# A state-space scan in four passes over pairs of channel chunks, with the decay in PSUM

## The edit

The scan runs in four passes instead of two: a pass is a pair of chunks (PAIR = 2) and one token half, with 16 states x 2 = 32 units. `y` then holds two chunks (four PSUM banks), and `decay` moves from a ring of four in SBUF to two slots of two PSUM banks each. `fed` and `state` stay rings of four. Each row of B and C is used by two units at a time and is loaded twice, once for each pair of chunks: 64 loads each of B and C instead of 32. A VectorE loop body still takes two rows, now four units instead of eight.

```diff
--- before.py
+++ after.py
@@ -438,58 +438,64 @@
             decay_ready, input_ready = k.sem("mamba_decay_ready"), k.sem("mamba_input_ready")
             state_ready, out_ready, summed = k.sem("mamba_state_ready"), k.sem("mamba_out_ready"), k.sem("mamba_summed")
             y_ready, y_done = k.sem("mamba_y_ready"), k.sem("mamba_y_done")
-            QH = NST * DIC
+            PAIR, RING = 2, 4
+            UNITS = NST * PAIR
+            passes = [(c0, hh) for c0 in range(0, DIC, PAIR) for hh in range(2)]
             with ExitStack() as c2:
                 b_all = k.sb(c2, "mamba_b_all", [P, 2, HW])
                 c_all = k.sb(c2, "mamba_c_all", [P, 2, HW])
-                decay = k.sb(c2, "mamba_decay", [P, DIC, HW])
                 fed = g.xn[:].rearrange("p h (s t) -> p (h s) t", t=HW)
-                state = k.sb(c2, "mamba_state", [P, DIC, HW])
+                state = k.sb(c2, "mamba_state", [P, RING, HW])
                 read = k.sb(c2, "mamba_read", [P, 2, HW])
                 skip_diag = k.sb(c2, "mamba_skip_diag", [P, DIC, P])
-                y = k.ps(c2, "mamba_y", [P, DIC, 2, 512])
+                y = k.ps(c2, "mamba_y", [P, PAIR, 2, 512])
+                decay = k.ps(c2, "mamba_decay", [P, 2, 1024])
                 block = c2.enter_context(nc.Block())
-                by_batch = [decay[:, c].rearrange("p (b l) -> p b l", l=L) for c in range(DIC)]
-                def load(sp, n, s):
-                    sp.dma_start(b_all[:, s], b_dram[ds(n, 1), :].partition_broadcast(P)).then_inc(b_loaded[s], 16)
-                    sp.dma_start(c_all[:, s], c_dram[ds(n, 1), :].partition_broadcast(P)).then_inc(c_loaded[s], 16)
+                by_batch = [decay[:, s, 0:HW].rearrange("p (b l) -> p b l", l=L) for s in range(2)]
+                def load(sp, row, s):
+                    sp.dma_start(b_all[:, s], b_dram[ds(row, 1), :].partition_broadcast(P)).then_inc(b_loaded[s], 16)
+                    sp.dma_start(c_all[:, s], c_dram[ds(row, 1), :].partition_broadcast(P)).then_inc(c_loaded[s], 16)
                 @block.sync
                 def _(sp):
                     for s in range(2):
                         load(sp, s, s)
-                    with loop(sp, 2 * NST - 2, 2) as n:
-                        for s in range(2):
-                            sp.wait_ge(out_ready, 2 + DIC * (n + s + 1))
-                            after_wait(sp, g)
-                            load(sp, n + s + 2, s)
+                    for again in range(2):
+                        before = 2 * NST * again
+                        with loop(sp, 2 * NST - 2, 2) as n:
+                            for s in range(2):
+                                sp.wait_ge(out_ready, 2 + PAIR * (before + n + s + 1))
+                                after_wait(sp, g)
+                                load(sp, n + s + 2, s)
+                        if again == 0:
+                            for s in range(2):
+                                sp.wait_ge(out_ready, 2 + PAIR * (2 * NST - 2 + s + 1))
+                                load(sp, s, s)
                 @block.scalar
                 def _(act):
-                    for hh in range(2):
+                    for p, (c0, hh) in enumerate(passes):
                         tok = slice(hh * HW, (hh + 1) * HW)
                         with loop(act, NST, 2) as n:
                             for s in range(2):
-                                for c in range(DIC):
-                                    act.wait_ge(state_ready, hh * QH + DIC * (n + s) + c + 1)
-                                    src = dt[:, c, tok].rearrange("p (b l) -> p b l", l=L)
-                                    act.activation(by_batch[c][:, :, 1:], src[:, :, 1:], ACT.Exp, scale=a_neg[:, c, ds(n + s, 1)]).then_inc(decay_ready, 1)
+                                for c in range(PAIR):
+                                    act.wait_ge(state_ready, p * UNITS + PAIR * (n + s) + c + RING - 1)
+                                    src = dt[:, c0 + c, tok].rearrange("p (b l) -> p b l", l=L)
+                                    act.activation(by_batch[c][:, :, 1:], src[:, :, 1:], ACT.Exp, scale=a_neg[:, c0 + c, ds(n + s, 1)]).then_inc(decay_ready, 1)
                 @block.gpsimd
                 def _(pool):
-                    for hh in range(2):
+                    for p, (c0, hh) in enumerate(passes):
                         tok = slice(hh * HW, (hh + 1) * HW)
                         with loop(pool, NST, 2) as n:
                             for s in range(2):
-                                pool.wait_ge(b_loaded[s], 8 * NST * hh + 8 * n + 16)
-                                for c in range(DIC):
-                                    pool.wait_ge(state_ready, hh * QH + DIC * (n + s) + c + 1)
-                                    pool.tensor_tensor(fed[:, c], u[:, c, tok], b_all[:, s], ALU.mult).then_inc(input_ready, 1)
+                                pool.wait_ge(b_loaded[s], 8 * NST * p + 8 * n + 16)
+                                for c in range(PAIR):
+                                    pool.wait_ge(state_ready, p * UNITS + PAIR * (n + s) + c + 1)
+                                    pool.tensor_tensor(fed[:, PAIR * s + c], u[:, c0 + c, tok], b_all[:, s], ALU.mult).then_inc(input_ready, 1)
                 @block.vector
                 def _(dve):
@@ -497,58 +503,57 @@
                         diag = dve.tensor_scalar(skip_diag[:, c], g.ident[:], skip[:, c:c + 1], None, ALU.mult)
                     diag.then_inc(skip_ready, 1)
-                    for c in range(DIC):
-                        zeros = dve.memset(by_batch[c][:, :, 0:1], 0.0)
-                    zeros.then_inc(state_ready, DIC)
+                    for s in range(2):
+                        zeros = dve.memset(by_batch[s][:, :, 0:1], 0.0)
+                    zeros.then_inc(state_ready, RING)
                     dve.memset(read[:, :, 0:1], 0.0).then_inc(out_ready, 2)
-                    for hh in range(2):
-                        tok = slice(hh * HW, (hh + 1) * HW)
+                    for p, (c0, hh) in enumerate(passes):
                         with loop(dve, NST, 2) as n:
-                            q0 = hh * QH + DIC * n
+                            q0 = p * UNITS + PAIR * n
                             def scan(q):
                                 dve.wait_ge(decay_ready, q0 + q + 1)
                                 dve.wait_ge(input_ready, q0 + q + 1)
                                 dve.wait_ge(out_ready, q0 + q)
-                                dve.tensor_tensor_scan(state[:, q % DIC], decay[:, q % DIC], fed[:, q % DIC], 0.0, ALU.mult, ALU.add).then_inc(state_ready, 1)
+                                dve.tensor_tensor_scan(state[:, q % RING], decay[:, q % 2, 0:HW], fed[:, q % RING], 0.0, ALU.mult, ALU.add).then_inc(state_ready, 1)
                             def read_out(q):
-                                if q % DIC == 0:
-                                    dve.wait_ge(c_loaded[q // DIC], 8 * NST * hh + 8 * n + 16)
-                                dve.wait_ge(state_ready, q0 + q + DIC + 1)
+                                if q % PAIR == 0:
+                                    dve.wait_ge(c_loaded[q // PAIR], 8 * NST * p + 8 * n + 16)
+                                dve.wait_ge(state_ready, q0 + q + RING + 1)
                                 dve.wait_ge(summed, q0 + q + 1)
-                                dve.tensor_tensor(read[:, q % 2], state[:, q % DIC], c_all[:, q // DIC], ALU.mult).then_inc(out_ready, 1)
+                                dve.tensor_tensor(read[:, q % 2], state[:, q % RING], c_all[:, q // PAIR], ALU.mult).then_inc(out_ready, 1)
                             scan(0)
-                            for q in range(1, 2 * DIC):
+                            for q in range(1, 2 * PAIR):
                                 scan(q)
                                 read_out(q - 1)
-                            read_out(2 * DIC - 1)
-                        dve.wait_ge(y_ready, hh + 1)
-                        for c in range(DIC):
+                            read_out(2 * PAIR - 1)
+                        dve.wait_ge(y_ready, p + 1)
+                        for c in range(PAIR):
                             for w in range(2):
                                 part = slice(hh * HW + w * CW, hh * HW + (w + 1) * CW)
-                                dve.tensor_tensor(xs[:, c, part], y[:, c, w, 0:CW], gate[:, c, part], ALU.mult).then_inc(y_done, 1)
+                                dve.tensor_tensor(xs[:, c0 + c, part], y[:, c, w, 0:CW], gate[:, c0 + c, part], ALU.mult).then_inc(y_done, 1)
                 @block.tensor
                 def _(pe):
                     pe.wait_ge(skip_ready, 1)
-                    for hh in range(2):
-                        if hh:
-                            pe.wait_ge(y_done, 2 * DIC * hh)
-                        for c in range(DIC):
+                    for p, (c0, hh) in enumerate(passes):
```

(13 more changed lines are left out.)

## The program it belongs to

```python
def step(h, inp):
    x_t, dt_t, B_t, C_t = inp
    A_bar = jnp.exp(dt_t[..., None] * A)
    h = A_bar * h + dt_t[..., None] * B_t[:, None, :] * x_t[..., None]
    y_t = jnp.einsum('bdn,bn->bd', h, C_t)
    return (h, y_t)
h0 = jnp.zeros((Bsz, D_INNER, D_STATE), xc.dtype)
_, ys = jax.lax.scan(step, h0, xs)
y = jnp.moveaxis(ys, 0, 1) + xc * D
y = y * jax.nn.silu(z)
```

## Baseline

| | us |
|---|---|
| Time before, median of 3 runs | 2721.99 (2719.16 to 2728.14) |
| Span of the profiled execution, first to last instruction | 2718.7 |
| Busy over the span: PE, DVE, ACT, POOL | 2083.7, 1901.3, 979.9, 955.0 |
| Busy in lines of the scan: GpSimd product (L492), VectorE recurrence (L514), VectorE product (L521), ScalarE exp (L481) | 395.3, 378.1, 249.4, 132.2 |
| HBM read, whole span | 185.25 MB |

### Profiler output for the unedited kernel

The page is one execution under the profiler, slowest core; times in us unless marked ns, Lnnn a source line. Parts: engine busy times, 40 slices in busy tenths (PEclk is TensorE's granted clock), DMA queues, the critical chain, the costliest instruction groups (busy, mean ns, idle before and its releaser), DMA issues. The chain is left out here.

```text
span 2718.7 us, 36741 instructions
## 1 busy us (share of the span) xinstructions
PE 2083.7 (77%) x10486; PEld 1140.3 (42%) x10486; DVE 1901.3 (70%) x3096; ACT 979.9 (36%) x1976; POOL 955.0 (35%) x603
## 2 busy tenths in 40 slices
PE   6945555655576888887779999997888779994777
PEld 2311212212233666653333333335544436561677
DVE  5679999999956777766755555555643356667894
ACT  2732222222203777762355555551122111111221
POOL 1056665666614222200036666661000002231232
PEclk8967776777787999998979999998999789996788
DMA  1011111111105665533015554535201151116320
GB/s 57 0 52 46 48 46 54 41 41 54 53 8 135 151 137 131 138 75 113 1 53 177 169 169 145 161 105 171 94 0 34 22 162 70 62 62 206 120 77 27
DMA packets 128350, 235.59 MB, mean 87 GB/s; under 512 B 33606, under 2 KB 88807, under 8 KB 125720
## 3 DMA queue, kind: packets, MB, share of 16 engines
q1 hardware_dynamic: 110648, 191.60, 24.2%
q0 software_dynamic: 13824, 37.77, 4.4%
q10 hardware_dynamic: 3808, 5.38, 0.7%
HBM read 185.25 MB, written 49.44 MB: 86 GB/s over the span
## 5 line engine op out<-in xcount | busy, mean ns | idle before, releaser
L551 PE MATMUL mamba_y<-mamba_read,ident 128*128 128x448 f32 x512 | 331.7, 797 | 272.0 <-DVE mamba_read L521 272.0
L492 POOL TENSOR_TENSOR xn<-mamba_u,mamba_b_all 128x896 f32<-128x896 f32 x128 | 395.3, 3113 | 328.8 <-DMA mamba_b_all<-mamba_b 251.4
L514 DVE TENSOR_TENSOR_SCAN mamba_state<-mamba_decay,xn 128x896 f32<-128x896 f32 x128 | 378.1, 2963 | 5.2 <-ACT mamba_decay L481 5.2
L551 PEld LDWEIGHTS mamba_y<-mamba_read,ident 128*128 128x128 f32 x512 | 124.6, 266 | 478.9 <-DVE mamba_read L521 397.6
L481 ACT ACTIVATE mamba_decay<-mamba_dt,mamba_small 128x888 f32<-128x888 f32 x128 | 132.2, 1035 | 439.5 <-DVE mamba_state L514 439.4
L521 DVE TENSOR_TENSOR mamba_read<-mamba_state,mamba_c_all 128x896 f32<-128x896 f32 x128 | 249.4, 1958 | 0.0
L2377 ACT ACTIVATE moe_w_tile<-moe_w 128x1216 f32 x144 | 175.1, 1217 | 145.1 <-PE moe_y_ps L2329 130.1
L2314 PE MATMUL moe_up_ps<-moe_w_tile,moe_xT 128*64 128x352 f32 x1152 | 204.3, 476 | 1.4 <-issue 1.3
L962 DVE CUSTOM_DVE_ANT_0 xattn_sm<-xattn_s_ps,xattn_mask 112x375 f32<-112x375 f32 x256 | 138.6, 545 | 82.8 <-PE xattn_s_ps L855 71.7
L2276 POOL DMA_INDIRECT moe_y<-moe_y_sb,moe_index x144 | 155.9, 1082 | 112.6 <-DVE moe_y_sb L2350 86.9
L1053 ACT ACTIVATE xattn_prob<-xattn_sm,xattn_least 112x375 f32<-112x375 f32 x256 | 154.4, 604 | 74.3 <-DVE xattn_least L962 70.1
(11 more groups left out here) (309 smaller groups left out, 3819.8 us busy)
## 6 DMA issues: line engine op xcount, KB each, us to landing
moe_w<-moe_w SPq DMA_DIRECT2D x64, 480.0 KB
soft_w<-soft_w SPq DMA_DIRECT2D x16, 1024.0 KB, 8.5
mamba_b_all<-mamba_b SPq DMA_DIRECT2D x32, 448.0 KB, 3.5
mamba_c_all<-mamba_c SPq DMA_DIRECT2D x32, 448.0 KB, 4.6
moe_f_part<-moe_y SPq DMA_DIRECT2D x14, 1024.0 KB, 5.6
soft_logits<-soft_logit SPq DMA_DIRECT2D x28, 512.0 KB, 2.6
soft_logit<-soft_logits SPq DMA_DIRECT2D x14, 1024.0 KB, 5.1
xattn_ks<-xattn_k_parts SPq DMA_DIRECT2D x32, 375.0 KB, 6.7
```

The source lines that it names most:

```text
L492: pool.tensor_tensor(fed[:, c], u[:, c, tok], b_all[:, s], ALU.mult).then_inc(input_ready, 1)
L514: dve.tensor_tensor_scan(state[:, q % DIC], decay[:, q % DIC], fed[:, q % DIC], 0.0, ALU.mult, ALU.add).then_inc(state_ready, 1)
L551: mm = pe.matmul(y[:, q % DIC, w, 0:CW], g.ident[:], read[:, q % 2, w * CW:(w + 1) * CW], start=False, stop=False, skip_group_check=True)
```

## Measured

The edit saved 4.5% of the run time.

The changed kernel takes 2601.6 us (median; 2595.0 to 2612.1) beside 2725.1 us for the kernel before (median of four runs now): a ratio of 0.955 (95% interval 0.952 to 0.958), 123 us less. The span of its profiled execution is 2593.2 us, 125.5 less than before.

The account below looks back on a forecast made before the run. VectorE and GpSimd excluding each other bound the old scan, the B reload the new: 32 bodies of 15.6 us make 500, pass ends add about 10, saving about 115 from 627. Forecast 2608 us, between 2565 and 2665.

Parts of the forecast that it names:

- VectorE and GpSimd exclude each other while VectorE reads two SBUF operands, and this sets the stage: Scan before the change: turns with GpSimd make 4.95 us a unit, 634 us for 128 units, beside 627 measured.
- A recurrence with one operand in PSUM runs beneath GpSimd: Scan recurrence: with its decay in PSUM, GpSimd should work beneath it; VectorE alone would need 390 us.
- The new limit is the reload of the B row: Changed scan: 3.9 us from the freeing read to the first GpSimd product, now every two units, sets the pace.
- A body of four units takes 14.2 us by its chain, 16 to 18 where reads wait, 15.6 on the whole: Scan loop: reload, two GpSimd products, two recurrences, two reads make 14.2 us; 16 to 18 with waits; 15.6 taken.
- 500 us for the bodies, 10 for two more pass ends, 115 us saved: Scan stage: 32 bodies make 500 us, two more pass ends about 10, saving about 115 from 627.
- The strongest way to no gain, 2790 us, if the recurrence still excluded GpSimd: Scan: 4.95 us a unit stays and reloads add time, about 2790 us; chance of slower 0.05.
- the shorter reload distance: Scan, in the no-gain case: reloads every two units add about 2 us a body.

## Looking back

### Why the prediction was right

The main cause: the kernel is 123 us faster because the recurrence, with one operand in PSUM, no longer takes turns with GpSimd. This was shown on kernels that also check the bounds of loaded expert numbers, which costs some 150 us in another stage. There, putting the two decay slots back in SBUF, and nothing else, raised the changed kernel from 2757.2 to 2873.0 us, within 2 us of the old one with the same checks (2874.1).

- *VectorE and GpSimd exclude each other while VectorE reads two SBUF operands, and this sets the stage.* Right. In the kernel before, a unit's recurrence (1.99 us), product with C (1.06) and the 1.9 us by which VectorE was held add up to 634 us for 128 units; the scan stage took 629. The trace bears out one hold a unit: 65 recurrences and 62 products with C, 127 for 128 GpSimd products, were held, by 239 us in all. With GpSimd's product cut to 8 of 896 columns, VectorE's instructions all ran near their shortest and the stage fell from 631 to 395 us, near the 390 that VectorE's own work needs.
- *A recurrence with one operand in PSUM runs beneath GpSimd.* Right: all 128 took 1.99 to 2.02 us, also the 70 that ran wholly beneath GpSimd products, and the median product fell from 2.92 to 2.07 us. The Trainium skill (SBUF — State Buffer, "Who interferes with whom") says that a VectorE instruction with at most one SBUF input does not contend with GpSimd, outside its 2-port performance modes; the trace agrees (1.99 to 2.02 us beneath GpSimd).
- *The new limit is the reload of the B row.* Right. VectorE in the changed kernel waits 63 us for GpSimd's first products after a reload, in which the new row reaches GpSimd 3.9 us after the product with C that frees its slot. With four slots for the rows of B and C in place of two, again with the bounds checks, this wait fell from 57 us to nothing and the time by 56 us (2757.2 to 2700.8).
- *A body of four units takes 14.2 us by its chain, 16 to 18 where reads wait, 15.6 on the whole.* Right in size, with one step of the chain wrong. A body is one turn of VectorE's loop, four units; take it from the end of its second product with C to that of the next body. The 10 bodies in which no product with C was held took 14.0 to 14.6 us, the 18 in which GpSimd held a product with C 15.9 to 16.8, and the 3 across a turn between passes 16.4. But the chain was counted as two GpSimd products, two recurrences and two products with C after the reload. In the trace the second GpSimd product runs beneath the first recurrence, and three recurrences follow one another on the chain: 3.9 + 2.1 + 3 x 2.0 + 2 x 1.06 = 14.1. The total came out by luck, because a GpSimd product and a recurrence both take about 2 us. That the average met 15.6 is luck too: it goes by how many products with C are held, which was not worked out. From the first recurrence to the last product with C, the 32 bodies and three turns between passes took 496.7 us, 15.5 each, with 19 held; with the bounds checks 25 were held and the stage took 514 us.
- *500 us for the bodies, 10 for two more pass ends, 115 us saved.* Right in the total, not in its parts. The stage measured 507 us, a saving of 122, and the time forecast, 2608 us, is 6 above the 2601.6 measured. But bodies and turns together took 496.7 us. A body across a turn took about 2 us more than one in which nothing on VectorE was held, so two more pass ends cost some 4 us and not 10. The sum left out the 5.9 us of the stage before the first recurrence and the 4.7 after the last product with C, and these fill the gap.
- *The strongest way to no gain, 2790 us, if the recurrence still excluded GpSimd.* The condition did not hold, and its price was too high. With the decay in SBUF and four passes kept, the case itself, the kernel was no slower than before (2873.0 beside 2874.1 us). The step that failed was to add the shorter reload distance on top of the unchanged holds: VectorE did idle 69 us before recurrences for 6, but it was then held less (recurrences and products with C took 557 us for 627), and the stage was 636 us beside 631.

### What to carry to other kernels

When two engines' instructions both stretch by a fixed amount, about the length of the other's instruction, add the stretch to the shortest durations of the busier engine, end to end. If the sum is the stage (634 and 629 us here), they take turns. Taking one operand out of the shared memory then ends that without touching either engine's work. Moving a VectorE operand that ScalarE writes anyway into PSUM cost neither engine anything here (recurrence 1.99 us at its shortest either way, exp 1.04 before and 1.00 after). It did need four free PSUM banks, which came from four passes and twice the loads of B and C. Before counting the gain, look for what was hidden behind the turns: here a 3.9 us reload, needed twice as often, kept 63 us, and two more slots for the rows of each of B and C took 53 us off the stage (514 to 461).

### What was not expected of the hardware

- Doubling the loads of B and C (HBM read 185.25 to 214.61 MB) and running four passes for two made no measurable difference while the decay lay in SBUF: 2873.0 us, beside 2874.1 us in the kernel before (both with the bounds checks). They were not free: two effects cancelled. VectorE idled 63 us more before recurrences and was held some 70 us less within its instructions. No run shows that this would be so elsewhere.
- GpSimd can be held for more than one VectorE instruction: with GpSimd's product cut to 8 columns, 0.2 us at its shortest, one lasted 3.96 us, through two products with C and a recurrence on VectorE.
- Checking the bounds of loaded expert numbers in the routed-experts stage cost about 150 us (2728.0 to 2874.1 us in the kernel before), while the instructions that use them kept their duration: the copy of a weight tile had a median of 783 ns without the checks and 784 with them. Where in that stage the time went was not followed up.
